# A four-stage fp32 kernel: the softmax attention is started batch by batch, its outputs are turned on VectorE, and statistics, fills and loads move into the stage ahead

**Trace summary.** The page is one execution under the profiler, slowest core; times in us unless marked ns, Lnnn a source line. Parts: engine busy times, 40 slices in busy tenths (PEclk is TensorE's granted clock), DMA queues, the critical chain, the costliest instruction groups (busy, mean ns, idle before and its releaser), DMA issues. The chain is left out here.

```text
span 1000.2 us, 17637 instructions
## 1 busy us (share of the span) xinstructions
PE 775.2 (78%) x6736; PEld 339.7 (34%) x6736; DVE 678.7 (68%) x1293; ACT 517.2 (52%) x994; POOL 237.2 (24%) x287
## 2 busy tenths in 40 slices
PE   4747998887623999970889899999999999628770
PEld 2315224663312666650411122222222222415650
DVE  5647997447676444438598899999999981573345
ACT  2563543265621333320516788888888887303342
POOL 0001101033205566634372200000000000026650
PEclk9967999998855999995956999999999999958995
DMA  3080000000070111114577221303300000051112
GB/s 105 0 168 3 2 1 13 5 4 1 0 291 31 40 43 43 41 31 143 175 156 185 77 48 30 75 6 72 76 2 3 2 2 2 17 224 43 42 33 87
DMA packets 40218, 58.06 MB, mean 58 GB/s; under 512 B 12025, under 2 KB 27393, under 8 KB 39369
## 3 DMA queue, kind: packets, MB, share of 16 engines
q1 hardware_dynamic: 36168, 48.82, 18.2%
q0 software_dynamic: 3968, 8.13, 3.1%
HBM read 37.99 MB, written 14.75 MB: 53 GB/s over the span
## 5 line engine op out<-in xcount | busy, mean ns | idle before, releaser
L867 DVE TENSOR_REDUCE arena<-psum 128x1 f32<-128x1024 f32 x256 | 301.0, 1216 | 26.5 <-PE psum L749 23.7
L963 ACT ACTIVATE arena<-psum 128x512 f32<-128x512 f32 x512 | 266.9, 604 | 53.1 <-PE psum L763 53.1
L749 PE MATMUL psum<-arena 56*128 56x512 bf16 x512 | 181.4, 413 | 8.4 <-DVE arena L867 4.7
L763 PE MATMUL psum<-arena 59*128 59x512 bf16 x512 | 157.8, 389 | 8.9 <-ACT arena L963 6.1
L774 PE MATMUL psum<-arena 128*32 128x512 f32 x1024 | 137.9, 611 | 8.7 <-issue 8.7
L763 PEld LDWEIGHTS psum<-arena 59*128 59x128 bf16 x512 | 37.8, 94 | 171.2 <-ACT arena L963 147.2
L437 POOL DMA_INDIRECT rows_y<-arena x62 | 62.8, 1012 | 64.0 <-DVE arena L392 61.3
L352 PEld LDWEIGHTS psum<-arena 128*128 128x128 f32 x496 | 62.9, 193 | 38.9 <-issue 25.5
L352 PE MATMUL psum<-arena 128*128 (+1 forms) x496 | 67.3, 279 | 10.7 <-ACT arena L416 10.7
L343 PE MATMUL psum<-arena 128*128 x124 | 68.0, 632 | 2.3 <-DVE arena L377 2.1
L432 POOL DMA_INDIRECT arena<-rows_x,arena x62 | 61.3, 989 | 34.7 <-issue 16.4
(11 more groups left out here) (292 smaller groups left out, 1138.7 us busy)
## 6 DMA issues: line engine op xcount, KB each, us to landing
arena<-scr_k SPq DMA_DIRECT2D x15, 448.0 KB
arena<-scr_q SPq DMA_DIRECT2D x15, 448.0 KB
arena<-in_f_up SPq DMA_DIRECT2D x1, 4096.0 KB, 13.0
arena<-rows_y SPq DMA_DIRECT2D x12, 256.0 KB, 4.8
scr_q<-arena SPq DMA_DIRECT2D x8, 384.0 KB, 3.7
arena<-in_f_down SPq DMA_DIRECT2D x1, 2048.0 KB, 17.9
rows_x<-xn SPq DMA_DIRECT2D x2, 1024.0 KB, 15.7
scr_k<-arena SPq DMA_DIRECT2D x8, 256.0 KB, 6.3
```

What stands on the lines that cost most here:

```text
L749: mm = pe.matmul(ps[:, bank + half, :], q[rows, k, h, (qh * 4 + qt) * P:(qh * 4 + qt + 1) * P], kk[rows, k, h, half * BLK:(half + 1) * BLK ...
L763: pe.matmul(ps[:, n % 3, :], kk[0:KA, k, h, kb * P:(kb + 1) * P], q[0:KA, k, h, qh * BLK:(qh + 1) * BLK], start=True, stop=True).then_inc( ...
L867: dve.tensor_reduce(mx[:, qh, h * 4 + qt:h * 4 + qt + 1], ps[:, bank:bank + 2, :].rearrange("p a b -> p (a b)"), X, ALU.max).then_inc(S("a ...
L963: act.activation(pt[:, (u % 3) * HG + h, :], ps[:, n % 3, :], ACT.Exp, scale=float(HD) ** -0.5).then_inc(S("a1_exp"), 1)
```

**Timings so far.**

| what | before |
|---|---|
| time, median of 3 runs | 999.55 us (998.99 to 1000.77) |
| profiled execution | 1001.5 us, span 1000.2 us |
| PE busy | 775.2 us, 78% |
| DVE busy | 678.7 us, 68% |
| ACT busy | 517.2 us, 52% |
| POOL busy | 237.2 us, 24% |
| first attention with its norm, 0 to 275 us of the span | PE granted clock 0.91 over 0 to 270 |
| first experts, 275 to 462 us | PE granted clock 0.93 over 300 to 448 |
| softmax attention, 462 to 868 us | over 545 to 842: PE busy 279.6 of 297 us, DVE 262.2, ACT 251.6, clock 0.99 |
| last experts, 868 to 1000 us | PE granted clock 0.82 over 900 to 1000 |

**Reference program.**

```python
x = x + _L0_attn_ref(_layernorm(x), ...)   # gated delta rule, convolutions, 4 heads
x = x + _L0_ffn_ref(_layernorm(x), ...)    # 8 experts, top 2, silu(gate) * up
x = x + _L1_attn_ref(_layernorm(x), ...)   # 16 heads of 8, rotary, softmax
x = x + _L1_ffn_ref(_layernorm(x), ...)    # 8 experts, top 1, then layer norm

# _L1_attn_ref, b=2, l=1024, H=16, HD=8
q = (x @ Wq.T + bq).reshape(b, l, H, HD).transpose(0, 2, 1, 3)
k = (x @ Wk.T + bk).reshape(b, l, H, HD).transpose(0, 2, 1, 3)
v = (x @ Wv.T + bv).reshape(b, l, H, HD).transpose(0, 2, 1, 3)
q = _apply_rope(q, cos, sin)
k = _apply_rope(k, cos, sin)
scores = jnp.einsum('bhsd,bhed->bhse', q, k) * scale
attn = jax.nn.softmax(scores, axis=-1)
out = jnp.einsum('bhse,bhed->bhsd', attn, v)
return out.transpose(0, 2, 1, 3).reshape(b, l, e) @ Wo.T + bo
```

**Change tried.** The norm's statistics are taken at the end of the stage ahead, block by block as `x` is finished, and ScalarE calls one square root at that stage's end. The routing tables of both expert stages are loaded in the stage ahead, as are the attention's weights and tables, and the attention's fills on GpSimd are made after the first experts' last scatter. The router's product is cut into four blocks of tokens. At the end of the first experts ScalarE multiplies the gathered rows with their gates, and VectorE adds whole blocks. The softmax attention turns only the first two blocks ahead of its first three projections, puts all projections ahead of the first maximum in other PSUM banks, stores the first four heads of three units first, and issues some splits in another order. Its outputs are turned in 32 by 32 squares on VectorE, divided there, packed and turned back, with the rows of Wo permuted to match; the products with Wo begin in the main loop's last steps.

```diff
-def norm_dve(c, x, eps, landed):
-
-    dve, own, k = c.dve, c.own_dve, c.turn
-    bn, mv, rs, xn = c.mem["bn"], c.mem["mv"], c.mem["rs"], c.mem["xn"]
-    for t in range(NT):
-        if t % TPB == 0 and landed:
-            dve.wait_ge(*landed[t // TPB])
+def norm_stats(c, x, n):
+    dve, own, bn, mv = c.dve, c.own_dve, c.mem["bn"], c.mem["mv"]
+    for t in range(n * TPB, (n + 1) * TPB):
         own.on(dve.bn_stats(bn[:, t, :], x[:, t, :]))
     dve.wait_ge(own.sem, own.n)
-    for t in range(NT):
+    for t in range(n * TPB, (n + 1) * TPB):
         own.on(dve.bn_aggr(mv[:, t, :], bn[:, t, :]))
+
...
+def norm_roots(c, eps):
+    dve, own, mv, rs = c.dve, c.own_dve, c.mem["mv"], c.mem["rs"]
     dve.wait_ge(own.sem, own.n)
     dve.tensor_scalar(rs[:], mv[:, :, 1], eps, None, ALU.add).then_inc(c.sem("n_var"), 1)
-    dve.wait_ge(c.sem("n_root"), k + 1)
+    dve.wait_ge(c.sem("n_root"), c.turn + 1)
     dve_step(c, dve.reciprocal(rs[:], rs[:]))
-    for t in range(NT):
-        dve.tensor_scalar(xn[:, t, :], x[:, t, :], mv[:, t, 0:1], rs[:, t:t + 1],
-                          ALU.subtract, ALU.mult).then_inc(c.sem("n_row"), 1)
-
-def norm_pe(c, banks):
+
...
+def norm_rows(c, x, n):
+    mv, rs, xn = c.mem["mv"], c.mem["rs"], c.mem["xn"]
+    for t in range(n * TPB, (n + 1) * TPB):
+        c.dve.tensor_scalar(xn[:, t, :], x[:, t, :], mv[:, t, 0:1], rs[:, t:t + 1],
+                            ALU.subtract, ALU.mult).then_inc(c.sem("n_row"), 1)
+
...
+def table_ahead(c):
+    k = c.turn
+    c.act.wait_ge(c.sem("ident"), 16)
+    c.act.activation(c.mem["aside"][:, k:k + 1], c.mem["ident"][:, k:k + 1], ACT.Sqrt)
 
...
-    pe.wait_ge(S("n_xnt"), NB * (c.turn + 1))
-    for q in range(4):
-        mm = pe.matmul(ps[32 * q:32 * q + 32, 2, :], weights, tokens[:, :, q, :], start=True, stop=True, skip_group_check=True)
+    for n in range(NB):
+        pe.wait_ge(S("n_xnt"), NB * c.turn + n + 1)
+        for q in range(4):
+            mm = pe.matmul(ps[32 * q:32 * q + 32, 2, n * P:(n + 1) * P], weights, tokens[:, n * TPB:(n + 1) * TPB, q, :],
+                           start=True, stop=True, skip_group_check=True)
...
+def tables_sp(c, w, name, top):
+    n, at = width_of(top), TABLES_AT
+    c.tables = 0
+    def load(mem, source, shape):
+        nonlocal at
+        c.mem[mem] = c.arena.cut(at, shape)
+        at += words_of(shape, F32)
+        assert at <= WORDS
+        c.sp.dma_start(c.mem[mem][:], source).then_inc(c.sem(name + "_tables"), 16)
+        c.tables += 16
...
-    norm_dve(c, x, 1e-5, None)
-    dve.wait_ge(c.loads.sem, c.loads.n)
+    dve, own, S = c.dve, c.own_dve, c.sem
+    norm_roots(c, 1e-5)
+    for n in range(NB):
+        norm_rows(c, x, n)
+    dve.wait_ge(S("f0_tables"), c.tables)
     route_dve(c, "f0", c.mem["f0_rb"], 2)
     gates_dve(c, "f0")
     experts_dve(c, "f0", 2, True)
+    back = c.mem["e_back"]
     for n in range(NB):
-        for k in range(2):
-            dve.wait_ge(c.sem(f"f0_back{n}{k}"), 16)
-            for t in range(n * TPB, (n + 1) * TPB):
-                own.on(dve.scalar_tensor_tensor(x[:, t, :], c.mem["e_back"][:, k, t, :], c.mem["g"][:, k, t:t + 1], x[:, t, :],
-                                                ALU.mult, ALU.add))
-            dve.wait_ge(own.sem, own.n)
+        at = slice(n * TPB, (n + 1) * TPB)
+        for k in (1, 0):
+            dve.wait_ge(S("f0_scaled"), 2 * n + 2 - k)
+            dve_step(c, dve.tensor_tensor(x[:, at, :], x[:, at, :], back[:, k, at, :], ALU.add))
+        norm_stats(c, x, n)
...
+    back, g = c.mem["e_back"], c.mem["g"]
+    c.act.wait_ge(c.sem("f0_gates"), 1)
+    for n in range(NB):
+        for k in (1, 0):
+            c.act.wait_ge(c.sem(f"f0_back{n}{k}"), 16)
+            for t in range(n * TPB, (n + 1) * TPB):
+                z = c.act.activation(back[:, k, t, :], back[:, k, t, :], ACT.Identity, scale=g[:, k, t:t + 1])
+            z.then_inc(c.sem("f0_scaled"), 1)
+    table_ahead(c)
 
...
+BANKS = ((0, 1), (2, 7), (0, 1), (2, 7), (0, 1), (5, 6), (3, 4), (2, 7))
+OUT_UNITS = {G * U - 7: 0, G * U - 5: 1}
...
+def attn1_ahead(c):
+    pool, at = c.pool, AHEAD_AT
+    for name, shape, dtype in (("a1_k", [P, NG, HG, L], BF16), ("a1_va", [P, NTB, NH, 32], F32), ("a1_ms", [P, 3, 32], BF16)):
+        c.mem[name] = c.arena.cut(at, shape, dtype)
+        at += words_of(shape, dtype)
+    two = float(np.frombuffer(np.array([0x3F803F80], np.uint32).tobytes(), np.float32)[0])
+    pool_step(c, pool.memset(c.mem["a1_k"][32:64].rearrange("p g h t -> p (g h t)").bitcast(F32), two))
+    pool_step(c, pool.memset(c.mem["a1_va"][:], 0.0))
+    pool_step(c, pool.memset(c.mem["a1_va"][:, :, :, HD:HD + 1], 1.0))
+    pool_step(c, pool.memset(c.mem["a1_ms"][:], 0.0))
+
...
+def attn1_loads(c, w):
+    at = TABLES_AT - 3076
+    c.ahead = Count(c.nc, "ahead")
...
-    norm_pe(c, (4, 5))
-    pe.wait_ge(c.loads.sem, c.loads.n)
+    norm_pe(c, NORM_BANKS, (0, 1))
+    pe.wait_ge(c.ahead.sem, c.ahead.n)
...
     project(2)
+    norm_pe(c, NORM_BANKS, (2, 3))
     project_v(0)
     project_v(1)
     project(3)
     project_v(2)
     project_v(3)
-    project(4)
-    project(5)
-    project(6)
-    project(7)
+    for n in LATER:
+        project(n)
...
-        if not beside and u >= G * U - G + 1:
-            out_turned(u - (G * U - G + 1))
+        if u in OUT_UNITS:
+            project_out(OUT_UNITS[u])
     values(G * U - 2)
+    project_out(2)
     values(G * U - 1)
-    out_turned(G - 1)
-    for b in range(NB):
-        pe.wait_ge(S("a1_at"), (b // QH + 1) * NG)
-        for j in range(TPB):
-            mm = pe.transpose(ps[:, b % 3, j * P:(j + 1) * P], m["xn"][:, b * TPB + j, :], m["ident"][:])
-        mm.then_inc(S("a1_att"), 1)
-        if b == 2:
-            pe.wait_ge(S("a1_ct"), 1)
-    for b in range(NB):
-        pe.wait_ge(S("a1_ct"), b + 1)
-        for j in range(TPB):
-            mm = pe.matmul(ps[:, 3 + b, j * D:(j + 1) * D], xnT[:, (b * TPB + j) * P:(b * TPB + j + 1) * P],
-                           m["a1_wo"][:], start=True, stop=True)
-        mm.then_inc(S("a1_out"), 1)
+    project_out(3)
...
+    o, rd, halves, rows = m["a1_o"], m["a1_rd"], G * QH, m["xn"][:].rearrange("p t d -> p (t d)")
+    def turn(n):
+
+        k, g, b = n % 2, n // QH % NG, n // QH // NG * QH + n % QH
+        ob = m["a1_ob"][:, k, :].rearrange("p (t d) -> p t d", d=32)
+        oc = rows[:, b * BLK:(b + 1) * BLK].rearrange("p (t d) -> p t d", d=32)
+        if n < halves - 1:
+            dve.wait_ge(S("a1_o"), n + 1)
+            dve_step(c, dve.transpose(m["a1_ob"][:, k, :], o[:, n, :]))
+        else:
+            dve.wait_ge(S("a1_pv"), G * U)
+            dve_step(c, dve.transpose(m["a1_ob"][:, k, :], ps[:, 7, :]))
+        dve_step(c, dve.reciprocal(rd[:, k, :], ob[:, :, HD]))
+        own.on(dve.tensor_tensor(oc[:, :, g * HD:(g + 1) * HD], ob[:, :, 0:HD],
+                                 rd[:, k, :].unsqueeze(2).broadcast_to([P, BLK // 32, HD]), ALU.mult))
+    def turn_back(b):
+        dve.wait_ge(own.sem, own.n)
+        dve.transpose(m["xnT"][:, b * BLK:(b + 1) * BLK], rows[:, b * BLK:(b + 1) * BLK]).then_inc(S("a1_back"), 1)
+    def add_out(b):
         dve.wait_ge(S("a1_out"), b + 1)
         xb = x[:, b * TPB:(b + 1) * TPB, :]
-        own.on(dve.tensor_tensor(xb, xb, ps[:, 3 + b, :].rearrange("p (t d) -> p t d", d=D), ALU.add))
+        dve_step(c, dve.tensor_tensor(xb, xb, ps[:, 3 + b, :].rearrange("p (t d) -> p t d", d=D), ALU.add))
+        norm_stats(c, x, b)
...
+    dve.wait_ge(S("a1_biased"), 1)
+    for n in range(2 * NG):
+        turn(n)
+    turn_back(0)
+    turn_back(1)
+    for n in range(2 * NG, halves - 1):
+        turn(n)
+        if n >= halves - 3:
+            add_out(n - halves + 3)
+    turn_back(2)
+    add_out(2)
+    turn(halves - 1)
+    turn_back(3)
+    add_out(3)
...
+    biased(6)
+    biased(5)
     following(3)
-    for n in range(4, 8):
-        biased(n)
-    for n in range(4, 8):
+    biased(4)
+    biased(7)
+    for n in (4, 5):
         leading(n)
         following(n)
+    leading(6)
     for u in range(G * U):
         for h in range(HG):
             n = u * HG + h
@@ -961,14 +1061,16 @@
             if h == 0 and u >= 3:
                 act.wait_ge(S("a1_pv"), u - 2)
             act.activation(pt[:, (u % 3) * HG + h, :], ps[:, n % 3, :], ACT.Exp, scale=float(HD) ** -0.5).then_inc(S("a1_exp"), 1)
+        if u == 0:
+            following(6)
+        if u == 1:
+            leading(7)
+        if u == 2:
+            following(7)
         if u > 1 and u % NTB == 1:
             act.wait_ge(S("a1_pv"), u - 1)
             act.copy(o[:, u // NTB - 1, :], ps[:, 7, :]).then_inc(S("a1_o"), 1)
...
-    two = float(np.frombuffer(np.array([0x3F803F80], np.uint32).tobytes(), np.float32)[0])
-    kwords = m["a1_k"][32:64].rearrange("p g h t -> p (g h t)").bitcast(F32)
-    pool.memset(kwords, two).then_inc(S("a1_ones_k"), 1)
-    pool.wait_ge(S("a1_ones_k"), 1)
```

(147 more changed lines are left out.)

80 lines of the change are left out of this document (42 added, 38 removed).

**Predicted.** With the steady loop's work kept and TensorE busy 94% of it, only three stage openings and the attention's tail could gain: 10.5 + 6 + 5 + 3.5 = 25 us, less 1 for stalls, giving 975.5 us, range 966 to 985.

**Effect.** New time over old: 0.984, so faster.

| | before | after |
|---|---|---|
| time, median | 999.62 us (998.99 to 1000.77, 4 runs) | 984.75 us (982.48 to 987.55, 4 runs) |
| ratio to before | | 0.984, interval 0.9813 to 0.9867 |
| profiled execution | 1001.5 us, span 1000.2 us | 987.55 us, span 986.2 us |
| PE, DVE, ACT, POOL busy | 775.2, 678.7, 517.2, 237.2 us | 769.3, 686.6, 524.3, 236.9 us |

The account below looks back on a forecast made before the run.

Parts of the forecast that it names:

- Opening of the attention: Start of the softmax attention up to its first score: shorter by 10.5 us, 1.5 of it after the first maximum.
- the first maximum 9 us sooner: Softmax attention's start: net of leaving statistics, fills and two blocks, smaller stores, and ScalarE's loss, some 9 us.
- the loss by ScalarE's scaling: Before the softmax attention: ScalarE scales 32 tiles, 12.6 us against VectorE's 9.36; with a last add and statistics about 5 us lost.
- The two-block opening: Softmax attention's start: two of four blocks leave the path ahead of the first projection, about 2 us gained.
- The smaller first stores: Softmax attention's start, ahead of the first maximum: smaller first stores should give 1 to 2 us.
- The steady loop: Main loop of the softmax attention, about 300 us: keeps its work, so no time gained or lost there.
- The tail: Softmax attention's last steps to the next stage: TensorE's savings and a 6.5 us VectorE chain instead of 8.4, together 6 us.
- The 1 us for the output products: Attention's last steps: early output products take about 1 us off the 5 us that TensorE gives back.
- late turns: Attention's outputs turned late: 1 us taken off the summed gain for their stalls.
- The borders of the experts: Openings of both expert stages: last experts gain 5 us, first experts 3.5 us, mostly by statistics taken earlier.
- the router's product in blocks: Opening of the last experts: the router's product cut into blocks gives 0.7 us.
- The way to the other side: Steady loop: TensorE's clock held near 0.9 instead of 0.99 adds some 28 us, 1003 us; chance of slower 0.02.

**Why the prediction was right in direction and 9 us too low.**

**Main cause of the measured 15 us.** The opening of the softmax attention, from the load of the experts' rows to the first score, fell from 81.4 to 70.8 us, and the border to the last experts (last sums of the softmax attention to the roots of the next norm) from 12.8 to 6.5 us. In the opening the cause is two moves that need each other: the fills and the norm statistics both went ahead of the stage. With only the fills put back, the kernel took 997.0 us instead of 984.75 (0.9944 of the kernel before timed beside it, instead of 0.984); with only the statistics put back, 991.25 us (0.9903). From the load's issue to the end of the 16 norm rows the traces give:

| | statistics in the stage | statistics ahead |
|---|---|---|
| fills in the stage | 27.8 us (kernel before) | 31.7 us |
| fills ahead | 26.3 us | 21.5 us (the change) |

All cells but the first also hold the new end of the experts' stage (ScalarE multiplies the gathered rows with their gates and then loads the square root's table), which cost 2.85 us up to the next stage's first operation. So statistics and fills both in the stage would stand at some 30.7 us with it (an estimate, 27.8 + 2.85). From there the statistics alone gain nothing (31.7), the fills alone 4.4, and both 9.2 us. The reason can be read in the rows. Before, the big fill ran from 462.10 to 469.02; the statistics beside it took 3.19 us for 16 rows, and the small operation on 128x16 numbers behind them took 2.48 us, ending as the fill ended, so only the second fill was left to the norm rows (6.69 us). With the statistics ahead and the fills in the stage, the norm rows met both fills and took 13.93 us, one of them 7126 ns and one 3680 ns where the median was 345. With both ahead the small operation took 0.17 us and the 16 rows 4.19. The Trainium skill, page "SBUF — State Buffer", section "Who interferes with whom", says that VectorE in its two-port mode and GpSimd share one pair of ports, and that whoever comes first keeps it for the whole instruction while the other stands still. The trace agrees, in the row of 7126 ns beside the 6.92 us fill. The statistics took 3.19 us beside the same fill and 3.19 us in the last experts, where no such fill ran.

**Opening of the attention: forecast 10.5 us, measured 10.6, and that agreement is luck.** Terms made up for each other, and the trace was a favourable one: the kernels with the one transfer moved, whose opening is the same code, took 72.8 and 73.7 us from the load of the experts' rows to the first score and not 70.8, which makes 7.8 to 8.6 us of gain. In the changed kernel's trace it gained 6.4 us to the end of the norm rows, from there to the first maximum 3.4 (22.7 to 19.3), and from there to the first score 0.8 (30.85 to 30.0), where 1.5 was forecast. The forecast put the first maximum 9 us sooner, though its listed terms (statistics 4.5, rows 2.5, blocks 2, stores 1 to 2, less 5 for ScalarE) add to 5 or 6 only. The small operation held up by the fill was not among them (2.48 to 0.17 us), and the loss by ScalarE's scaling was taken too high: a tile of 128x128 took 0.30 us (24 in 7.12 us), not the 0.39 of a neighbouring form of the instruction. With the statistics in the stage in both, the load's issue to the stage's first operation took 16.5 us, against 13.66 before: 2.85 us lost and not 5. Of these the scaling is only 0.9 (load's issue to the last add's end 14.13 against 13.26); the other 2.0 lie between the last add and the next stage's first operation, beside ScalarE's load of the square root's table (1.28 us), which the change put at the stage's end and the forecast had at nothing. That it is this load which holds the border is argued from the rows; no run leaves it out.

The two-block opening, forecast at 2 us, was worth 0 to 1.0. With all four blocks turned first the kernel took 989.45 us, a ratio of 0.9855 against 0.984, and the first projection came 1.8 us later after the norm rows' start, but it ran at the full clock (granted 1.00 against 0.52). That gave back half of the 1.8 us against the changed kernel's trace, and all of it against three others with the two-block opening, where the first maximum came 24.5 us after the rows' start too. The smaller first stores, forecast at 1 to 2 us, fit the rows, though no run isolates them: the first store's issue to the first maximum took 15.98 us before (483.06 to 499.04) and 14.68 after (473.42 to 488.10).

**The steady loop: forecast 0, measured +6.9 us. This is the step that failed.** It was put at nothing because the loop keeps its work. The transfers that feed its first steps were left out. The change issues the stores of the projection's last four units of 512 tokens (4 to 7), waits for all of them, and only then sends the second row of maxima. In the changed kernel that row was ready at 536.69 but its store was issued at 543.59, the first score of step 8 (counted from 0) waited 6.31 us for it, and TensorE then worked 6.3 us at a granted 0.53. The kernel before had the same wait at 2.57 us, in plain sight of its trace, and had two of the four units' stores ahead of the row. With only this transfer moved ahead of the stores the changed kernel took 979.3 us instead of 984.75, no score waited for it, and the clock was 1.00 from 540 to 560 us where it had been 0.74; first score to last experts' norm rows fell from 342.4 to 333.0 us. With the transfer between the second and the third unit's stores the stretch took 333.2 us; in the other three kernels that leave it behind all four it took 340.8 to 342.2 us. So 7.6 to 9.4 us of this stretch, and some 7 us of the time by the ratios (0.984 to 0.977), were given back by one transfer's place in the queue.

**The tail: forecast 6 us, measured 1.6 + 1.9.** The chain from the last sums to the next stage was sized rightly: 6.5 us with the statistics in it, as forecast; of the 6.3 us saved there, 4.4 are the statistics, which the forecast booked with the last experts. TensorE was to give back 5 us, since VectorE turns the outputs, less 1 us for the early output products. Not all of it came: last maximum to last sums took 36.9 us before and 35.3 after, 1.6 us gained. The 5 us were right: seven of the last steps took 3.09 us from value product to value product before, and 2.39 without the turned outputs, 4.9 us together. The 1 us for the output products was the wrong term: two steps with such a product took 3.15 us instead of 2.39, and a third stands between the last two value products and held them 1.1 us apart, 2.6 us together. And the last sums' turn started 1.0 us late, because VectorE was at an addition and its statistics, which is the 1 us that the forecast took off for late turns. All this is read from the rows of two traces; no run isolates it.

**The borders of the experts.** The last experts gained their 4.4 us of statistics as forecast. For the router's product in blocks, forecast at 0.7 us, the gain varies with the trace: start of the norm rows to the turn of the logits took 8.11 us before and 6.23 after in the first experts, 7.25 and 6.30 in the last, but with the one transfer moved the same code took 7.04 and 7.30 us. The first experts gained 3.1 us locally (last add to roots 4.75 to 1.64 us), yet their norm stood at 279.64 us against 279.81. The missing 3 us arose ahead of the last adds, where the change only adds nine small loads (near 160 us) and takes the opening norm's statistics block by block, and where the clock differs: between 240 and 250 us the granted clock was 0.84 in the kernel before and 0.50 in the changed one. The same code in the kernel with the one transfer moved was granted 0.81 there, and its norm stood at 276.48 us, the 3 us sooner that were forecast. Stretches of the kernel before, the changed one and that one:

```profile
240.00:250.00 10.00, 6.51 (x38) 3.81 (x37) 8.12 (x18) 3.14 (x6) 5.16 (x5) 0.84 0.00 1
```

```profile
240.00:250.00 10.00, 8.26 (x31) 5.04 (x29) 6.29 (x15) 1.34 (x3) 3.79 (x3) 0.50 0.00 1
```

```profile
240.00:250.00 10.00, 6.45 (x37) 3.76 (x37) 7.31 (x17) 3.13 (x6) 5.57 (x5) 0.81 0.00 1
```

Over six profiles of the same code up to that norm its place ranged from 276.5 to 282.9 us, with a mean of 279.7, and the stretch was granted 0.50 in four of them; the two traces with the code of the kernel before stand at 279.8 and 278.8, with 0.84 and 0.80. So on average the forecast 3 us did not arrive. Whether the change itself brings the low clock more often, or these few traces fell so, stays open.

**The way to the other side.** A granted clock of 0.9 through the steady loop, which would have made 1003 us, did not come: it was 1.00 from 555 to 817 us.

**What to carry to other kernels.**

Before a loop's work is called unchanged, look in the trace for the transfers that its first steps wait for, and keep a small transfer that is needed first ahead of bulk stores in its queue: here one such place was worth some 7 us of the time, since TensorE waited 6.3 us and then ran at about half clock. Price fills and VectorE work together, since what runs beside a fill decides what the fill will hold up: by the estimate above, moving only the statistics would have gained nothing. Add up the terms that a forecast lists before writing its net. And where a stretch of a few microseconds decides between two readings, compare it in every trace that holds the same code: here 1 us that looked like the gain of the two-block opening was missing in three of four.

**What the runs showed of the hardware.**

- Beside GpSimd's fills 16 norm rows took 13.93 us against 4.19, nearly all of it in two whole waits (rows of 7126 and 3680 ns, median 345 ns), and a VectorE operation on 128x16 numbers took 2.48 us against 0.17; the batch-norm statistics beside the same fill were not held up (3.19 us for 16).
- The same instructions ran at a granted 0.50 or about 0.8 in one stretch of the first attention, and a group of 16 small products (128x24) took 3.45 us or 1.86 us accordingly. The Trainium skill, page "TensorE: Matmul & The Clock Gate", section "What's actually happening", says that the gate has two levels and that its timing does not start with the kernel, so that the point of change varies from run to run. The granted 0.50 and 1.00 here (1.2 and 2.4 GHz) agree with the two levels; that the spread here comes from this timing no run shows.
- A stall of 5.2 us cost more than its length: TensorE was busy for all of the next 6.3 us, but at a granted 0.53, and a group of its work there took 0.60 us where the same operation took 0.39 us in the loop.
